# Attention rebuilt: projection weights multiplied once, queries and keys laid out by head through DRAM, causal mask inside the clip

### Which function is being tuned?

```python
c_q = x @ W_DQ                              # 128 -> 32
Qc = (c_q @ W_UQ).reshape(B, S, 16, 8)      # per head
Qr = rope((c_q @ W_QR).reshape(B, S, 16, 4))
c_kv = x @ W_DKV                            # 128 -> 32
Kc = (c_kv @ W_UK).reshape(B, S, 16, 8)
Kr = rope(x @ W_KR)                         # 4 wide, shared by all heads
V = (c_kv @ W_UV).reshape(B, S, 16, 8)
scores = clip(concat(Qc, Qr) @ concat(Kc, Kr).T, -80, 80)
weights = softmax(where(causal, scores, -inf) / sqrt(12))
y = (weights @ V).reshape(B, S, 128) @ W_O
```

### What was edited?

The products W_DQ·W_UQ, W_DQ·W_QR, W_DKV·W_UK, W_DKV·W_UV are formed once on TensorE, so that queries, keys and rotary rows of all heads come straight from the normalised input, four groups of three matmuls per batch. Their high and low parts are split once per batch, stored to DRAM by dimension and head, and loaded again as slots of 36 rows per head; two heads lie at partitions 0 and 64, and a score matmul contracts over 36 rows. Scores use five banks in two parts, the exponential is taken in two instructions, and one pass of VectorE clips and masks: the upper limit is an array that is zero above the diagonal. The hardware loops over the middle batches are unrolled in all stages.

```diff
-            body(0, False, True)
-            with eng.Fori(1, NB - 1) as b:
-                body(b, False, more)
-            body(NB - 1, True, more)
+            for b in range(NB):
+                body(b, b == NB - 1, b == 0 or more)
...
+            def rows_out(b):
+                for tiles, rows, done in (((q_hi, q_lo), q_rows, "q_lo"), ((k_hi, k_lo), k_rows, "k_lo")):
+                    sp.wait_ge(S["attn"][done], b + 1)
+                    for x in range(2):
+                        sp.dma_start(rows[b % 2, x, 0:DH].rearrange("d h l -> (d h) l"), tiles[x].bitcast(F32)).then_inc(s_rows, 16)
+                sp.wait_ge(S["attn"]["rot_lo"], b + 1)
+                for x, tile in enumerate((r_hi, r_lo[:])):
+                    for half, rows in enumerate((q_rows, k_rows)):
+                        sp.dma_start(rows[b % 2, x, DH:DH + DR].rearrange("d h l -> (d h) l"),
+                                     tile[64 * half:64 * half + 64, :].bitcast(F32)).then_inc(s_rows, 16)
+
+            def slots_in(b, half):
+                sp.wait_ge(s_rows, 128 * (b + 1))
+                if b:
+                    sp.wait_ge(S["attn"]["scores"], 2 * (NPAIR * (b - 1) + 4 * half + 4))
+                s4, n = slice(4 * half, 4 * half + 4), DH + DR
+                for j in range(2):
+                    q, k = (rows[b % 2].rearrange("x d (j s) l -> j (x d) s l", j=2)[j][:, s4, :] for rows in (q_rows, k_rows))
+                    r = 64 * j
+                    for dst, src in ((QS[r:r + 2 * n, s4, :], q), (QS[r + 2 * n:r + 3 * n, s4, :], q[0:n]),
+                                     (KS[r:r + n, s4, :], k[0:n]), (KS[r + n:r + 3 * n, s4, :], k)):
+                        sp.dma_start(dst.bitcast(F32), src).then_inc(s_slots[half], 16)
+
+            if n_phases > 1:
+                for b in range(NB):
+                    rows_out(b)
+                    slots_in(b, 0)
+                    slots_in(b, 1)
...
-                                pool.wait_ge(s["clip"], 3 * (NPAIR * b + pr) + g + 1)
-                                v = t[:, at:at + 2 * (L if g < 2 else L // 2)].rearrange("p (j l) -> p j l", j=2)[:, :, 0:w]
-                                nc.gpsimd.tensor_tensor(v, v, tri[:, :, 0:w], ALU.mult).then_inc(s["masked"], 1)
+            def rotated(b):                         # GpSimd
+                s = S["attn"]
+                pool.wait_ge(s["rope_cos"], b + 1)
+                pool.wait_ge(s["rope_sin"], b + 1)
+                nc.gpsimd.tensor_tensor(lgT[:], ck_x[:], lgT[:], ALU.add).then_inc(s["rot"], 1)
+                pool.wait_ge(s["rot_hi"], b + 1)
+                pool.wait_ge(s_rows, 128 * b)
+                nc.gpsimd.tensor_tensor(r_lo[:], lgT[:], r_hi.bitcast(F32), ALU.subtract).then_inc(s["rot_lo"], 1)
...
+                    def exp(b, pr, part):           # ScalarE
                         act.wait_ge(s["av"], at_least(4 * b + pr // 2 - 1))
-                        for k in ks:
-                            act.wait_ge(s["scores"], 5 * (NPAIR * b + pr) + k + 1)
-                            nc.scalar.activation(pb[:, pr % 4, k * L:(k + 1) * L], bank[:, (5 * pr + k) % 4, :], ACT.Exp,
-                                                 scale=QK_SCALE).then_inc(s["exp"], 1)
+                        act.wait_ge(s["scores"], 2 * (NPAIR * b + pr) + part + 1)
+                        banks = slice(0, 2) if part == 0 else slice(2, 5)
+                        nc.scalar.activation(pb[:, pr % 4, banks.start * L:banks.stop * L], bank[:, banks, :].rearrange("p a l -> p (a l)"),
+                                             ACT.Exp, scale=QK_SCALE).then_inc(s["exp"], 1)
...
+                    def clip(b, pr, part):          # VectorE
+                        dve.wait_ge(s["exp"], 2 * (NPAIR * b + pr) + part + 1)
+                        w = P * (1 + part)
+                        t = pb[:, pr % 4, 2 * L * part:2 * L * (part + 1)].rearrange("p (j l) -> p j l", j=2)
+                        cap = caps[:, 0, 0:2 * w].rearrange("p (j l) -> p j l", j=2)
+                        V.scalar_tensor_tensor(t[:, :, 0:w], t[:, :, 0:w], P_LOW, cap, ALU.max, ALU.min)
+                        ins = V.tensor_scalar(t[:, :, w:L], t[:, :, w:L], P_LOW, P_HIGH, ALU.max, ALU.min)
+                        if part:
+                            t = pb[:, pr % 4, 4 * L:5 * L]
+                            ins = V.scalar_tensor_tensor(t, t, P_LOW, caps[:, 1, :], ALU.max, ALU.min)
+                        ins.then_inc(s["clip"], 1)
...
-            def queries(b, pr, i, bk=psQ):
-                mm(bank[:, bk, :], pair_w[:, pr, :], CQ[:, bass.ds(b * L, L)], start=True, stop=False)
-                mm(bank[:, bk, :], rot_sel[:, pr, :], rot_hi[:, rot], start=False, stop=False)
-                mm(bank[:, bk, :], rot_sel[:, pr, :], rot_lo[:, rot], start=False, stop=True).then_inc(S["attn"]["qp_ps"], 1)
-            def keys(b, pr, i, bk=psK):
-                mm(bank[:, bk, :], pair_w[:, NPAIR + pr, :], CK[:, bass.ds(b * L, L)], start=True, stop=True).then_inc(S["attn"]["kp_ps"], 1)
+            def prepare(b, step, bk=psT):           # step 0 to 3 beside pairs 0 to 3 of the batch before
+                pe.wait_ge(x_lo_ready, NB * A + b + 1)
+                shared(S["attn"][("q_lo", "k_lo", "rope_cos", "rope_sin")[step]], b + 1, bk)
+                m = (0, 3, 1, 2)[step]
+                three(bank[:, bk, :], attw_hi[:, m, :], attw_lo[:, m, :], b).then_inc(S["attn"]["prep_ps"], 1)
...
+                    def scores(b, pr, part):
+                        i = NPAIR * b + pr
+                        if pr % 4 == 0:
+                            pe.wait_ge(s_slots[pr // 4], 128 * (b + 1))
+                        pe.wait_ge(s["exp"], at_least(2 * i - 1 + part))
+                        order = (((0, 0, 0, 0), (1, 0, 1, 0)),
+                                 ((1, 2, 4, L // 2), (0, 3, 2, 0), (1, 3, 3, 0), (0, 1, 2, P), (1, 1, 3, P), (0, 2, 4, 0)))[part]
+                        for j, kt, bk, col in order:
+                            r = slice(64 * j, 64 * j + 3 * (DH + DR))
+                            if (j, kt) == (0, 2):
+                                pe.wait_ge(s["half"], i + 1)
+                            ins = mm(bank[:, bk, col:col + L - P * kt], KS[r, pr, kt * P:(kt + 1) * P], QS[r, pr, kt * P:L], start=True, stop=True)
+                            if (j, kt) == (1, 2):
+                                ins.then_inc(s["half"], 1)
+                        ins.then_inc(s["scores"], 1)
```

More of the change, by code:

```diff
@@ L123, in lay_out @@
     out["ebias"] = np.tile(g["L0_ffn_expert_bias"][None, :], (P, 1))
-    kr = g["L0_attn_W_KR"]
+    heads = list(range(0, NH, 2)) + list(range(1, NH, 2))
     swap = [1, 0, 3, 2]
[L127 to L153, removed]
+    uq, uk = (g[k].reshape(DL, NH, DH)[:, heads].transpose(0, 2, 1).reshape(DL, P) for k in ("L0_attn_W_UQ", "L0_attn_W_UK"))
+    qr = g["L0_attn_W_QR"].reshape(DL, NH, DR)[:, heads]
+    aw = np.zeros((P, 9, P), f)
+    aw[:DL, 0], aw[:DL, 4] = g["L0_attn_W_DQ"].T, g["L0_attn_W_DKV"].T
+    aw[:DL, 1], aw[:DL, 5], aw[:DL, 6] = uq, uk, g["L0_attn_W_UV"]
+    for c, dims in enumerate(([0, 1, 2, 3], swap)):
+        aw[:DL, 2 + c, :P // 2] = qr[:, :, dims].transpose(0, 2, 1).reshape(DL, P // 2)
+        aw[:, 7 + c, P // 2:] = np.repeat(g["L0_attn_W_KR"][:, dims], NH, axis=1)
+    out["attw"] = aw.reshape(P, -1)
     out["wo"] = g["L0_attn_W_O"]
@@ L231, in macaron @@
         mix_lo = mix_w[:, 10 * P:20 * P].rearrange("p (a b) -> p a b", a=10)
-        rot_hi, rot_lo = mix_w[:, 0:2 * L], mix_w[:, 2 * L:4 * L]
-        rot_sel = sb("rot_sel_s", [P, NPAIR, P], F32R)
+        q_hi, q_lo, k_hi, k_lo, r_hi = (mix_w[:, i * L:(i + 1) * L] for i in range(5))
+        r_lo = sb("r_lo", [P, L], F32R)
         work = sb("work", [P, 20 * L])
@@ L291, in macaron @@
         s_tout = sem("tout_loaded")
[L292 to L293 removed]
+        s_raw = {k: sem(k + "_raw_loaded") for k in ("attw", "tin", "mixw")}
+        s_rows = sem("qk_rows_in_dram")
+        s_slots = [sem("first_pairs_loaded"), sem("last_pairs_loaded")]
         s_late = sem("late_consts_loaded")
@@ L300, in macaron @@
         y_sb, y_ps = sem("y_in_sbuf"), sem("y_token_major")
-        w_hi = {k: sem(k + "_hi_ready") for k in ("up", "pairs")}
-        w_ready = {k: sem(k + "_split") for k in ("up", "router", "sel", "latent", "pairs", "tin", "mixw", "path", "rot", "tout")}
+        w_hi = {k: sem(k + "_hi_ready") for k in ("up", "attw")}
+        w_ready = {k: sem(k + "_split") for k in ("up", "router", "sel", "attw", "tin", "mixw", "path", "tout")}
         setup_v, setup_p = sem("vector_setup"), sem("pool_setup")
@@ L348, in after_mix @@
         def after_mix(p, b):
-            return p > 0 and PHASES[p - 1] == "mix" and isinstance(b, int) and b == 0
+            return p > 0 and PHASES[p - 1] == "mix" and b == 0
         def at_least(value):
@@ L435, in _ @@
                     rstd_of(NB * (p + 1) - 1)
[L436 to L440, removed]
```

(112 more changed lines are left out.)

281 lines of the change are left out of this document (98 added, 183 removed).

### Where does the old version spend its time?

How to read it: one execution, slowest core, us unless ns; L and a number is a source line. 1 busy time by engine, 2 the same in 40 slices (tenths; PEclk the granted TensorE clock), 3 DMA queues, 4 the chain that set the end, 5 groups by cost and what they waited for, 6 DMA issues and landing times. The chain is left out here.

```text
span 771.6 us, 11290 instructions
## 1 busy us (share of the span) xinstructions
PE 653.8 (85%) x3068; PEld 447.5 (58%) x3084; DVE 575.7 (75%) x1166; ACT 413.9 (54%) x724; POOL 335.4 (43%) x284
## 2 busy tenths in 40 slices
PE   3899998779889798749999979798788785689997
PEld 2566755445545454436666657566557664467774
DVE  5878777899898989486867667777737776776774
ACT  2333433868778786313442447576554334367785
POOL 3300000556565564360200067576543332558886
PEclk9999999999999999788999989999999989899999
DMA  7100000000000000030000000000000000000000
GB/s 264 68 1 1 0 1 1 0 1 2 1 1 0 0 1 1 24 120 0 1 0 1 0 1 0 2 0 0 1 0 1 0 1 0 1 1 14 14 14 15
DMA packets 7580, 10.73 MB, mean 14 GB/s; under 512 B 1136, under 2 KB 6000, under 8 KB 7152
## 3 DMA queue, kind: packets, MB, share of 16 engines
q1 hardware_dynamic: 7536, 10.21, 3.9%
HBM read 9.16 MB, written 1.05 MB: 13 GB/s over the span
## 5 line engine op out<-in xcount | busy, mean ns | idle before, releaser
L455 POOL TENSOR_TENSOR work<-work,tri_s 128x256 f32<-128x256 f32 (+1 forms) x96 | 99.5, 1059 | 97.4 <-DVE work L1004 97.4
L1084 DVE SCALAR_TENSOR_TENSOR work<-bank,limit_s,work 128x512 f32<-128x512 f32 x128 | 90.3, 747 | 58.6 <-issue 24.9
L408 POOL TENSOR_TENSOR rstd<-veps,mhalf 128x4 f32<-128x4 f32 x24 | 26.3, 1095 | 190.7 <-DVE veps L754 190.2
L489 POOL TENSOR_TENSOR rot_sel_s<-work,QS 128x512 fp32r<-128x512 f32 x64 | 81.5, 1295 | 47.6 <-ACT QS L512 47.5
L627 ACT ACTIVATE work<-bank 128x512 f32<-128x512 f32 x160 | 85.9, 613 | 22.6 <-PE bank L1293 22.5
L678 ACT ACTIVATE work<-bank,tb_s 128x512 f32<-128x512 f32 x128 | 87.1, 681 | 18.4 <-PE bank L1131 18.0
L582 ACT ACTIVATE work<-bank 128x512 f32<-128x512 f32 x72 | 42.9, 598 | 81.5 <-PE bank L1131 80.2
L1223 PE MATMUL bank<-work,down_s 128*128 128x512 f32 x144 | 77.5, 621 | 5.7 <-DVE work L979 5.7
L1129 PE MATMUL bank<-xhi,up_hi 128*128 128x512 f32 (+1 forms) x144 | 73.5, 510 | 0.0
L1129 PE MATMUL bank<-xhi,tin_s 128*128 128x512 f32 (+1 forms) x128 | 65.2, 509 | 1.7 <-DVE dec L1077 1.7
L979 DVE TENSOR_TENSOR work<-work,bank 128x512 f32<-128x512 f32 x72 | 49.4, 687 | 18.5 <-PE bank L1131 16.3
(11 more groups left out here) (169 smaller groups left out, 1482.1 us busy)
## 6 DMA issues: line engine op xcount, KB each, us to landing
work<-in_pairs SPq DMA_DIRECT2D x1, 1152.0 KB, 5.3
X<-in_x SPq DMA_DIRECT2D x4, 256.0 KB, 5.5
work<-in_tout SPq DMA_DIRECT2D x1, 1024.0 KB, 6.2
work<-in_tin SPq DMA_DIRECT2D x1, 1024.0 KB, 8.3
out<-X SPq DMA_DIRECT2D x4, 256.0 KB, 2.3
work<-in_up SPq DMA_DIRECT2D x1, 896.0 KB, 6.3
work<-in_mixw SPq DMA_DIRECT2D x1, 640.0 KB, 3.9
down_s<-in_down SPq DMA_DIRECT2D x1, 576.0 KB, 7.3
```

The costliest lines, as they stand in the source:

```text
L455: nc.gpsimd.tensor_tensor(v, v, tri[:, :, 0:w], ALU.mult).then_inc(s["masked"], 1)
L489: nc.gpsimd.tensor_tensor(node_lo[i % 4], h_s[:, i % 4, :], node_hi[i % 4].bitcast(F32), ALU.subtract).then_inc(s["h_lo"], 1)
L1084: V.scalar_tensor_tensor(h_s[:, (i + c) % 4, :], bank[:, 6 + t % 2, :], limit[:, c:c + 1], act_s[:, (i + c) % 4, :], ALU.is_lt, ALU.mult). ...
```

### How fast was the old version?

| | us |
|---|---|
| median of 3 | 767.47 (767.19 to 768.67) |
| profiled execution | 773.37, span 771.6 |
| TensorE matmul busy | 653.8 (85%) |
| VectorE busy | 575.7 (75%) |
| ScalarE busy | 413.9 (54%) |
| GpSimd busy | 335.4 (43%) |
| mean granted TensorE clock | 0.952 |

### Did it help?

The edit cost 4.4% of the run time.

The kernel after takes 802.15 us (801.1 to 803.29) against 768.07 us before, measured beside it: a ratio of 1.0442 (95% interval 1.0415 to 1.0469), 34 us slower where 39 us faster was forecast.

A forecast was written before the change was run, and what follows sets the result against it. The prediction took VectorE to bound the attention stage, with TensorE's in-order queue close behind. Attention gain, DRAM stall and small gains summed as 767 − 45 + 10 − 4 = 728 us, range 706 to 753.

The forecast's parts named there:

- The work taken away: Attention stage: per-pair splits gone and clip at 2.9 us take 1.3 us a pair, or 41 us, from VectorE.
- at the same 90% the stage takes some 135 us: Attention stage: VectorE keeps about 122 us of work, still busy 90%, so the stage gets 45 us shorter.
- how the time could end slower: Attention: transfers at a third of the rate and single-buffered scores eat the gain, 775 us; chance of slower 0.09.
- the DRAM term: Four batch starts: the trip takes about 10 us where 9 to 12 are left, stalling 1 to 4 us each.
- The small term: Unrolled loops and the lost weight split in the first expert stage give back perhaps 4 us.

### Why was the prediction wrong?

The forecast said that VectorE bounded the attention stage and that with less work for it the stage would shrink in proportion. The work taken away was sized well: VectorE's clip takes 2.9 us a pair as forecast (its five pieces are off by up to 0.1 us each way, and that cancels), and its busy time in the stage fell by 47 us, from 163.35 to 116.39, against 41 us forecast.

**The step that failed is "at the same 90% the stage takes some 135 us".** The stage took 227.1 us, 37.6 us more than before. To keep its busy share of 90% an engine has to set the pace, and VectorE no longer does: it works 51% of the stage, ScalarE 44%, and TensorE 78% with many waits between. The pairs go at the pace at which TensorE and ScalarE release each other. Scores have one set of PSUM banks, so that the next scores wait for the exponentials of the pair before; and ScalarE's list has copies ahead of the next exponential that wait for matmuls late in TensorE's list. In one pair the scores were ready at 249.98 us and their exponential began at 255.60. ScalarE waited 58 us before three groups of such copies. With the same work in another order, exponentials before copies, the kernel took 785.39 us, 17 us less; these waits were 24.9 us, and TensorE's waits for exponentials fell from 38.1 to 13.7. The forecast named single-buffered scores in its sentence on how the time could end slower, and priced them in the sum at nothing.

**The second is the DRAM term, "10 us in all".** The trip was forecast from single loads of 1 MB at about 10 us, against 9 to 12 us of other work. At the one batch start followed through, about 10.6 us of work were left, as forecast, but from the last rotary rows to the first scores it took 16.9 us. TensorE waited 7.3 us for slots before the first batch and 9.7 us at the other three, 17 in place of 10. In the kernel as changed the slots of the later batches cost 13 us (loading them for the first batch alone: 789.41 us). That this is near the 10 forecast is luck: the slow pairs hid the rest. With the order of the queues mended they cost 785.39 − 755.91 = 29 us.

**Main cause.** The order of the queues and the slots from DRAM together make the slow-down: with the queues in the other order and the slots loaded once, the kernel took 755.91 us, 0.984 of the kernel before (0.980 to 0.988). That is 46 us off the 802.15, more than the 34 us of slow-down. Alone, neither takes away 34 us.

**A term the forecast did not have is TensorE's clock.** It was granted 0.96 over the stage before and 0.66 after. By these runs it is a part and not the main one. With score matmuls over 128 rows in place of 36 the clock of the stage rose to 0.84 and the traced stage was 10 us shorter; the kernel took 791 to 804 us, so at most 11 of the 34 us came back. With the order mended and the slots loaded once the kernel was faster than before at a stage clock of 0.78 only, and there 128 rows brought 11 us more (755.91 to 744.62). Both figures are net of a price: two heads' matmuls over 36 rows overlap, a pair's first two taking 0.50 us against 0.73 over 128 rows. But fewer waits also raised the clock, from 0.66 to 0.71 with the order and to 0.78 with both, so some of the 46 us came by way of it; how much was not separated.

**The small term is not contradicted.** The forecast gave 4 us back for the unrolled loops and a lost weight split together. What follows the attention stage took 437.5 us after; before, it took 447.4 us in one trace and 441.0 in that of the kernel before with 64-row score matmuls, which leaves those stages as they are. So the later stages gained 3 to 10 us. Ahead of the attention stage the expert work ended 5.7 us earlier than before, and the wait for the first batch's slots took that back. No run separates the unrolling.

**What stays open.** The rest between 744.62 us and the 728 us forecast was not looked for. Why the clock stood at 0.50 in the last batch, with TensorE busy 86% of 60 us, was not isolated either: 128 rows in place of 36 raised the clock of the stage, yet 64 rows in place of 128 in the kernel before left it at 0.94. Whether VectorE set the pace in the kernel before was not tested; TensorE was busy for 86% of that stage as well (162.22 of 189.5 us).

### What carries over to other kernels?

When a change takes work from the engine that sets the pace, do not scale the stage by that engine's busy share: write down the next ring of releases (scores, exponential, free bank, scores), with every instruction that stands between them in the in-order lists, and price that. Here three ScalarE copies of 0.6 us each stood ahead of an exponential; the order of the lists cost 17 us as it was and 789.41 − 755.91 = 33.5 us with the slots loaded once. Two waits in the same loop hide each other: taken away alone they gave 17 and 13 us, together 46, so a small gain from mending one is no evidence that it was not half of the cause.

### What did the hardware show?

- 1.2 MB of slots took 12.5 us from first issue to first use (10.6 us before the first batch), while the next 1.2 MB was issued behind them from 228.94 us; single loads of 1 MB in the kernel before landed in 6.2 to 8.3 us. How much of it is the second half's loads in between was not tried.
- Over the same stretch of 227.1 us TensorE was granted 0.66 with 36-row score matmuls and 0.83 with 128-row ones.
- Two 512-column matmuls over 36 rows, at partitions 0 and 64, took 0.50 us together at 2.4 GHz, where two over 128 rows took 0.73 us.
- Putting five 512-wide exponentials into one of 1024 (1030 ns) and one of 1536 (1456 ns) took ScalarE's busy time for them from 85.9 to 33.0 + 46.6 = 79.6 us, so few instructions save little there.
